# Cross attention over the head axis: minima and sums shared out anew, and a level search with seven candidates a step

### What is the reference?

```python
Q = _split_heads(query @ Wq + bq, B)            # B 8, S 256, 16 heads of 16
K = _split_heads(key @ Wk + bk, B)
V = _split_heads(value @ Wv + bv, B)
energy = jnp.einsum('bhqd,bhkd->bhqk', Q, K) / scale
energy = jnp.where(mask == 0, NEG_INF, energy)
attention = jax.nn.softmax(energy, axis=1)      # over the heads
x = jnp.einsum('bhqk,bhkd->bhqd', attention, V)
return x.transpose(0, 2, 1, 3).reshape(B, -1, D_MODEL) @ Wo + bo
```

### Which lines change?

In l3x the minimum is subtracted from all heads by VectorE, and the multiplies and subtractions of VectorE take two heads at a time. TensorE sums heads 0 to 7 with the identity as weight into a bank of PSUM of its own (`ps_sum`), VectorE the other eight. The keys are no longer spread into a tile padded with zeros: the scores are matmuls on 32 rows, and those of two heads alternate between two banks. GpSimd no longer copies x and the context; TensorE reads them in place. The loops over batches are unrolled. In l2f the search takes 10 steps of three bits with seven candidates.

```diff
-    STEPS, TRIES = 15, 3
-    BITS = 2 * STEPS
+    STEPS, TRIES = 10, 7
+    BITS = 3 * STEPS
...
-        reached, count = sb("reached", [P, TRIES, E, NT]), sb("count", [P, TRIES, E], BF16)
+        reached, count = sb("reached", [P, TRIES, E, NT], BF16), sb("count", [P, TRIES, E], BF16)
...
-                for j in range(TRIES):
-                    dve.tensor_tensor(reached[:, j, :, :], s, per_e(cand[:, j, :].bitcast(F32)), ALU.is_ge)
+                dve.tensor_tensor(reached[:, :, :, :], s.unsqueeze(1).to_broadcast([P, TRIES, E, NT]),
+                                  cand[:, :, :].bitcast(F32).unsqueeze(3).to_broadcast([P, TRIES, E, NT]), ALU.is_ge)
...
-        qt, kt = sb("qt", [P, NQ, S]), sb("kt", [P, NQ, PC, S])
+        qt, kt = sb("qt", [P, NQ, S]), sb("kt", [P, NQ, S])
...
-            def less_low(b, par):
-                pool.wait_ge(low_done, b + 1)
-                for h in range(HEADS - TAIL):
-                    at = e[par][:, h, :, :]
-                    pool.tensor_tensor(at, at, low[:, :, :], ALU.subtract).then_inc(sub_done, 1)
...
-                for h in range(HEADS):
-                    pe.wait_ge(s_taken, b * HEADS + h + 1)
+                for n in range(PAIRS):
+                    heads = (2 * n, 2 * n + 1)
+                    for h in heads:
+                        at = b * HEADS + h
+                        if at >= 2:
+                            pe.wait_ge(s_taken, at - 1)
                     for k in range(QT):
-                        mm = pe.matmul(ps_s[h % 2][:, k, :], kt[:, h // PC, h % PC, k * P:(k + 1) * P], qt[:, h // PC, :],
-                                       start=True, stop=True)
-                    mm.then_inc(s_done, 1)
+                        for h in heads:
+                            rows = slice(h % PC * SL, (h % PC + 1) * SL)
+                            mm = pe.matmul(ps_s[(b * HEADS + h) % 2][:, k, :], kt[rows, h // PC, k * P:(k + 1) * P], qt[rows, h // PC, :],
+                                           start=True, stop=True)
+                            if k == QT - 1:
+                                mm.then_inc(s_done, 1)
...
-                for j in range(PC):
-                    h = n * PC + j
-                    pe.wait_ge(prob_done, b * HEADS + h + 1)
-                    for k in range(QT):
+                for k in range(QT):
+                    for j in range(PC):
+                        h = n * PC + j
                         mm = pe.matmul(out[j * SL:(j + 1) * SL, 0, :], v[par][:, k, h, :], e[par][:, h, k, :], start=False,
                                        stop=k == QT - 1, skip_group_check=True)
...
+            def add(b, par, n):
+
+                if n == 0 and b:
+                    pe.wait_ge(sum_taken, b)
+                pe.wait_ge(exp_done, b * HEADS + 2 * n + 2)
+                for h in (2 * n, 2 * n + 1):
+                    mm = pe.matmul(ps_sum[:, :, :].rearrange("p k s -> p (k s)"), core.ident[:, :],
+                                   e[par][:, h, :, :].rearrange("p k s -> p (k s)"), start=h == 0, stop=h == 2 * ON_PE - 1)
...
-                        dve.tensor_tensor(at, at, share[:, :, :], ALU.mult).then_inc(prob_done, 1)
...
+                        dve.tensor_tensor(now, now, share[:, :, :].unsqueeze(1).to_broadcast(wide), ALU.mult).then_inc(prob_done, 1)
+                    elif kind == "sub":
+                        dve.tensor_tensor(then, then, low[:, :, :].unsqueeze(1).to_broadcast(wide), ALU.subtract).then_inc(sub_done, 1)
...
-            dve.memset(kt[:, :, :, :], 0.0)
-            dve.drain().then_inc(tables_ready, 1)
```

More of the change, by code:

```diff
@@ L2386, in _ @@
             pe.wait_ge(consts, 1)
-            with pe.Fori(0, STEPS) as k:
+            for k in range(STEPS):
                 pe.wait_ge(cnt_done, k + 1)
@@ L2494, in _ @@
             for j in range(TRIES):
-                dve.memset(bits[:, j, :], (j + 1) << (BITS - 2))
+                dve.memset(bits[:, j, :], (j + 1) << (BITS - 3))
             dve.wait_ge(expd, 1)
@@ L2503, in _ @@
             s = by_e[:, :, :]
-            with dve.Fori(0, STEPS) as k:
+            for k in range(STEPS):
                 dve.tensor_tensor(cand[:, :, :], cut[:, :].unsqueeze(1).to_broadcast([P, TRIES, E]), bits[:, :, :], ALU.bitwise_or)
                 dve.drain()
-                for j in range(TRIES):
-                    dve.tensor_tensor(reached[:, j, :, :], s, per_e(cand[:, j, :].bitcast(F32)), ALU.is_ge)
+                dve.tensor_tensor(reached[:, :, :, :], s.unsqueeze(1).to_broadcast([P, TRIES, E, NT]),
+                                  cand[:, :, :].bitcast(F32).unsqueeze(3).to_broadcast([P, TRIES, E, NT]), ALU.is_ge)
                 dve.drain()
@@ L2514, in _ @@
                 dve.wait_ge(tot_done, k + 1)
-                dve.scalar_tensor_tensor(step[:, :, :], ps_count.rearrange("p (j e) -> p j e", e=E), CAP - 0.5,
-                                         bits[:, 0, :].unsqueeze(1).to_broadcast([P, TRIES, E]), ALU.is_gt, ALU.mult)
+                dve.scalar_tensor_tensor(step[:, :, :], ps_count.rearrange("p (j e) -> p j e", e=E), CAP - 0.5, bits[:, :, :],
+                                         ALU.is_gt, ALU.mult)
                 dve.drain()
[L2519 to L2522, removed]
+                dve.tensor_reduce(gain[:, :], step[:, :, :].rearrange("p j e -> p e j"), AX.X, ALU.max)
+                if k + 1 < STEPS:
+                    dve.tensor_scalar(bits[:, :, :], bits[:, :, :], 0.125, None, ALU.mult)
                 dve.drain()
@@ L2624, in l3_cross_stage @@
     D, SL, PC, NQ, SCALE = 16, 32, 4, 4, 0.25
-    TAIL = 4
+    PAIRS = HEADS // 2
     with ExitStack() as ctx:
@@ L2633, in l3_cross_stage @@
         unif = [sb(f"unif{i}", [P, QT, S]) for i in range(2)]
-        xb, xt, ct = sb("xb", [P, QT, DM]), sb("xt", [P, FC, S]), sb("ct", [P, FC, S])
-        qt, kt = sb("qt", [P, NQ, S]), sb("kt", [P, NQ, PC, S])
+        xt = sb("xt", [P, FC, S])
+        qt, kt = sb("qt", [P, NQ, S]), sb("kt", [P, NQ, S])
         v = [sb(f"v{i}", [P, QT, HEADS, SL]) for i in range(2)]
@@ L2646, in l3_cross_stage @@
         ps_y = ps("ps_y", [P, QT, DM])
-        mask_loaded, mask_begun, mask_used = sem("mask_loaded"), sem("mask_begun"), sem("mask_used")
+        ps_sum = ps("ps_sum", [P, QT, S])
+        ON_PE = 4
+        sum_done, sum_taken = sem("sum_done"), sem("sum_taken")
+        mask_loaded, mask_used = sem("mask_loaded"), sem("mask_used")
         tables_ready, mask_made = sem("tables_ready"), sem("mask_made")
-        xb_ready, proj_done, proj_taken = sem("xb_ready"), sem("proj_done"), sem("proj_taken")
-        s_done, s_taken, low_done, exp_done = sem("s_done"), sem("s_taken"), sem("low_done"), sem("exp_done")
-        sub_done, own_sub_done = sem("sub_done"), sem("own_sub_done")
+        proj_done, proj_taken = sem("proj_done"), sem("proj_taken")
+        s_done, s_taken, exp_done = sem("s_done"), sem("s_taken"), sem("exp_done")
+        sub_done = sem("sub_done")
         prob_done, pv_done, o_taken = sem("prob_done"), sem("pv_done"), sem("o_taken")
@@ L2655, in l3_cross_stage @@
         NG = len(groups)
[L2657 to L2671, removed]
+        SECOND = [("project", 0), ("project", 1), ("project", 2), ("values", 0), ("add", 0), ("project", 3), ("add", 1), ("values", 1),
+                  ("add", 2), ("project", 4), ("add", 3), ("values", 2), ("values", 3), ("project", 5)]
+        at = (14.4, 15.6, 17.4, 19.5, 20.5, 21, 22, 23, 24, 25, 26, 27, 29.5, 31)
+        second = [(t, *item) for t, item in zip(at, SECOND) if item[0] != "add"]
+        copies = [(0.7 * (h + 1), "copy", h) for h in range(HEADS)]
+        exps = [(19.5 + 0.6 * h, "exp", h) for h in range(HEADS)]
+        mins = [(1.4 * (n + 1), "min", n) for n in range(1, PAIRS)]
+        probs = [(1.2 * n, "prob", n) for n in range(PAIRS)]
+        subs = [(16 + n, "sub", n) for n in range(PAIRS)]
+        sums = [(25 + n, "sum", n) for n in range(ON_PE + 1, PAIRS)] + [(40, "share", 0)]
         def turns(eng, turn):
[L2675 to L2678, removed]
+            for b in range(B):
                 turn(b, b % 2, B - 1 - b)
@@ L2686, in _ @@
                 prefetch(core, sp, after, len(core.stages))
-            with sp.Fori(0, B) as b:
+            for b in range(B):
                 sp.wait_ge(mask_used, b + 1)
@@ L2692, in _ @@
         def _(pool):
[L2693 to L2699, removed]
             def masks(b, par):
                 pool.wait_ge(mask_loaded, b * 16 + 16)
-                pool.wait_ge(pv_done, (b + 1) * NQ)
-                pool.sem_inc(mask_begun, 1)
+                if b >= 2:
+                    pool.wait_ge(pv_done, (b - 1) * NQ)
                 pool.tensor_scalar(unif[par][:, :, :], mask_i[:, :, :], 0.0, 1.0 / HEADS, ALU.is_equal, ALU.mult)
@@ L2728, in _ @@
             pool.sem_inc(mask_used, 1)
[L2729 to L2733, removed]
+            for b in range(B):
+                masks(b, b % 2)
```

(116 more changed lines are left out.)

10 lines of the change are left out of this document (removed).

### What does the profiler show before the change?

One profiled execution on the slowest core, in us unless ns is written; L12 is line 12 of the kernel. 1 busy time (PEld: TensorE's weight loads), 2 busy tenths in 40 slices (PEclk: granted clock), 3 DMA queues, 4 the chain that ended last, 5 costly groups with the idle time before them and its releaser, 6 DMA issues. The chain is left out here.

```text
span 3574.4 us, 53791 instructions
## 1 busy us (share of the span) xinstructions
PE 2828.8 (79%) x16648; PEld 2019.1 (56%) x16648; DVE 1969.3 (55%) x6469; ACT 1477.3 (41%) x3999; POOL 699.6 (20%) x631
## 2 busy tenths in 40 slices
PE   7999779779579999689477599588466787789865
PEld 5777556579457777455255377355344465556532
DVE  3444456410345445456688455477453564898974
ACT  4566445312236555255211144255211444554523
POOL 0000144100010000232000322332023331553420
PEclk9999989855789999899698799799777899899985
DMA  2000064113210000443100443443312641000000
GB/s 93 1 0 0 15 128 77 30 76 141 77 49 1 1 1 1 71 55 46 40 0 0 78 58 51 52 57 46 137 45 45 98 64 19 7 3 6 3 0 24
DMA packets 103662, 151.73 MB, mean 42 GB/s; under 512 B 23304, under 2 KB 88672, under 8 KB 98432
## 3 DMA queue, kind: packets, MB, share of 16 engines
q1 hardware_dynamic: 95595, 143.35, 19.6%
q0 software_dynamic: 3072, 4.20, 0.7%
q10 hardware_dynamic: 4756, 1.38, 0.3%
HBM read 76.12 MB, written 8.49 MB: 24 GB/s over the span
## 5 line engine op out<-in xcount | busy, mean ns | idle before, releaser
L2713 POOL TENSOR_TENSOR l3x_e<-l3x_e,l3x_low 128x512 f32<-128x512 f32 x96 | 162.9, 1731 | 137.8 <-DVEq L2902 137.8
L668 DVE CUSTOM_DVE_ANT_0 l1a_s_sb<-l1a_ps_s,causal 128x128 f32<-128x128 f32 (+1 forms) x256 | 81.5, 355 | 154.0 <-PE l1a_ps_s L484 150.5
L602 ACT ACTIVATE l1a_p_sb<-l1a_s_sb,l1a_row_min 128x128 f32<-128x128 f32 (+1 forms) x256 | 114.3, 447 | 97.6 <-DVE l1a_row_min L668 97.4
L658 DVE TENSOR_TENSOR l0a_s_sb<-l0a_s_sb,causal 128x128 f32<-128x128 f32 x256 | 63.4, 289 | 154.5 <-ACT l0a_s_sb L591 154.5
L1292 DVE CUSTOM_DVE_ANT_0 arena<-l1x_ps_s,l1x_nbias 128x256 f32<-128x256 f32 x256 | 95.3, 422 | 88.6 <-PE l1x_ps_s L1127 87.3
L2781 PE MATMUL l3x_ps_o<-l3x_e,l3x_v 128*32 128x256 f32 x512 | 100.4, 431 | 52.0 <-DVE l3x_e L2875 51.9
L2875 DVE TENSOR_TENSOR l3x_e<-l3x_e,l3x_share 128x512 f32<-128x512 f32 x128 | 140.2, 1151 | 0.8
L1292 DVE CUSTOM_DVE_ANT_0 arena<-l0x_ps_s,l0x_nbias 128x256 f32<-128x256 f32 x256 | 95.1, 421 | 80.9 <-PE l0x_ps_s L1127 80.0
L2898 DVE TENSOR_TENSOR arena<-l3x_e,arena 128x1024 f32<-128x1024 f32 x96 | 120.2, 1252 | 35.2 <-ACT l3x_e L2838 25.3
L2766 PE MATMUL l3x_ps_s<-l3x_qt,l3x_kt 128*128 128x256 f32 x512 | 120.6, 397 | 5.8 <-ACT l3x_v L2821 5.8
L600 ACT ACTIVATE l0a_p_sb<-l0a_s_sb 128x128 f32<-128x128 f32 (+1 forms) x256 | 90.7, 355 | 76.7 <-DVE l0a_s_sb L658 76.7
(11 more groups left out here) (739 smaller groups left out, 7697.2 us busy)
## 6 DMA issues: line engine op xcount, KB each, us to landing
l0f_w<-in_l0f_w_first SPq DMA_DIRECT2D x16, 1024.0 KB, 6.6
l0f_w<-in_l0f_w_second SPq DMA_DIRECT2D x8, 1024.0 KB, 5.7
l0x_kt<-l0x_k_part SPq DMA_DIRECT2D x48, 128.0 KB, 4.5
l0x_qt<-l0x_q_part SPq DMA_DIRECT2D x48, 128.0 KB, 4.6
l1x_kt<-l1x_k_part SPq DMA_DIRECT2D x48, 128.0 KB, 4.8
l1x_qt<-l1x_q_part SPq DMA_DIRECT2D x48, 128.0 KB, 4.9
l2a_kt<-l2a_k_part SPq DMA_DIRECT2D x48, 128.0 KB, 4.8
l2a_qt<-l2a_q_part SPq DMA_DIRECT2D x48, 128.0 KB, 5.1
```

What stands on the lines that cost most here:

```text
L602: last = act.activation(to, src, ACT.Exp, scale=-1.0, bias=row_min[:, h % RING, i:i + 1], accum_out=row_sum[:, h % RING, i:i + 1])
L2713: pool.tensor_tensor(at, at, low[:, :, :], ALU.subtract).then_inc(sub_done, 1)
```

### How long did it take before?

| | us |
|---|---|
| time, median of 3 runs | 3581.89 (3578.1 to 3587.9) |
| the profiled execution: its time, its span | 3576.14, 3574.4 |
| TensorE busy, VectorE busy, ScalarE busy, GpSimd busy | 2828.8, 1969.3, 1477.3, 699.6 |
| 3150 to 3200, inside l3x: TensorE, VectorE, ScalarE, GpSimd busy of 50 | 47.17, 45.08, 27.97, 20.71 |
| VectorE's 32 subtractions in l3x (L2889), mean of one | 1.719 |
| ScalarE's 128 exponentials in l3x (L2845), mean of one | 0.620 |

### What was predicted before the run?

VectorE was taken to bound l3x (45.1 of 50 us busy), TensorE close behind. Savings of 21 us over seven turns, 14 in the prologue and 11 in the level search sum to 46 us: 3536 us, range 3490 to 3565.

### Did it help?

The edit cost 0.6% of the run time.

The changed kernel takes 3603.77 us (median of 4 runs, 3600.11 to 3608.33); the kernel before, beside it, 3582.22 us. The ratio is 1.006 (95% interval 1.004 to 1.0079): slower by 21.6 us, where 46 us less were forecast.

What follows compares the result with a forecast made beforehand.

Steps and rivals of the forecast that it cites:

- VectorE's work: In l3x, VectorE's operations per batch were to take some 42 us where it had 48.7.
- The adds on TensorE: In l3x, eight identity matmuls of 512 columns a batch were to cost TensorE 0.93 us each, 7.4 us together.
- The overlap of the row strips: In l3x, scores on distinct row strips were to overlap as column strips do, giving back about the adds' 7.4 us.
- the first leg of the loop: In an l3x turn, residual add and statistics 1.6 us, multiplies and minima 20, first subtraction and exponentials 2.7.
- The last leg: In an l3x turn, adds, values, projections and output on TensorE were to take about 27 us.
- seven turns: In l3x, a turn of 51 us was to save 3 us, over seven turns 21 us.
- The way to end slower: In l3x, scores do not overlap and adds lengthen TensorE's work: 58 us a turn, 3595 us; chance of slower 0.02.
- The prologue: Before the l3x turns, most of a 10.8 us wait for zeroing kt and slow GpSimd subtractions go: about 14 us saved.
- The level search: In l2f, ten steps with 7 candidates at 4.0 us replace 15 of 3.4 us: 11 us less.

### Why was the prediction wrong?

**The main cause.** The change takes work from VectorE and GpSimd, but adds time to TensorE, and in the changed kernel TensorE's chain sets the turn of the last cross attention: 61.3 us instead of 54.2. One part is the identity matmuls that sum eight heads. With them alone taken out the turn fell to 51.3 us and the kernel from 3603.8 to 3544.2 us, 38 us faster than the kernel before; of the three parts it is the largest single one. The other two are in how the scores are made. On 32 rows TensorE's clock falls to the 1.2 GHz level, for the scores and for the query projection behind them: with 128 rows and nothing else altered the granted clock stood at 1.00, and the kernel took 3569.1 us. In pairs, the scores wait until both banks are copied: one head at a time it took 3574.9 us. With all three undone it took 3488.2 us, a turn of 43.9 us paced by VectorE; so once the adds were out, the scores were worth another 56.1 us, about as much as the adds (59.6). The kernels with scores on 128 rows sum four heads into each score. They show where the time goes, and are not kernels to use.

**VectorE's work: right in direction, 3.6 us too high.** 42 us a batch were forecast where 49 had been. It was 38.4 us busy. With GpSimd silent, a multiply of two heads takes 1216 ns, where one head had taken 1151 on average. The forecast read that average as the time beside GpSimd's subtractions. It mixes two cases: in one turn of the kernel before, eight multiplies almost all beside them took 11.34 us, 1.42 each, and one without them 0.69.

**The adds on TensorE: size right, place too cheap.** 0.93 us each was forecast; two take 1.88 to 1.98 us. The forecast let a saving of about as much on the scores pay for them. The scores took 8.9 us more instead, and without the adds and their waits the turn is 10.0 us shorter.

**The overlap of the row strips: right, but not cashed in.** Four score matmuls take 1.13 us at the full clock, against 1.97 us on 128 rows: 1.7 times as fast. The Trainium skill, "TensorE: Matmul & The Clock Gate", "Measured speedup vs the span model", has 3.07 times for four row tiles. Here two run at once, and no run has four. The gain went to the wait for ScalarE's two copies (1.23 us a pair) and to the halved clock (2.07 us for the same four). 16 heads took 23.7 us instead of 14.8.

**The step that failed: the first leg of the loop.** The forecast closed a loop: residual add and statistics 1.6 us, multiplies and minima 20, first subtraction and exponentials 2.7, then 27 us on TensorE; 51 us in all. The last leg held: from the first add (3221.36 us) to the next residual add (3248.12 us) are 26.8 us. The first, from one residual add to the first identity matmul, was to take 24.3 us and took 34.6 (3186.80 to 3221.36). It had been counted along VectorE alone. On TensorE the same stretch holds the scores with a wait after every pair, transposes and query projection at the low clock (8.4 us from 3209.79 to 3218.22, where the kernel with scores on 128 rows needs 5.0), and the first values. ScalarE takes the exponentials only after it has copied the query projection, so these came late too. The 10.3 us of this leg are the turn's whole miss: 61.3 us measured against 51. VectorE's wait of 13.7 us for the exponentials of heads 8 to 11 lies in the last leg, which had the adds in its 27 us. The forecast also counted seven turns, and only five have the full length; the loss of 33.7 us in this attention is those five and a prologue that gained nothing.

**The way to end slower: near in time by luck, wrong in mechanism.** It had scores without overlap, adds on top and 58 us a turn, 3595 us. Its own terms do not give that time: 3.8 us more over seven turns are 27 us, against 25 us saved in the prologue and the level search, about 3584 us. The adds were there. The scores did overlap, and were slow for the two other reasons: the wait for both banks and the low clock.

**The prologue: a term that was not there.** 14 us were to be saved by dropping the zeroing of the keys and GpSimd's subtractions. From the last statistics of the stage before to the first residual add it took 127.0 us before and 128.4 after. TensorE's wait of 10.8 us ended at the zeroing, but that took only 3.47 us, and most of the wait is the change of stage: 8.46 us of it are still there, now ended by GpSimd. The first batch's subtractions took 9.2 us on VectorE, where GpSimd's had taken 20.4, but its scores took 24.4 us instead of 14.6, and nearly used that up.

**The level search: right.** 11 us less were forecast at 4.0 us a step; the step takes 3.88 us, and the routed block (l2f) that holds the search became 11.0 us shorter.

### What carries over to other kernels?

Before work is moved to an engine, walk the turn once along each engine, in its own order, with its waits: here VectorE was 90% busy and TensorE 47 of 54 us, and a gain on the first was bought with 10 us on the second. When two heads share a pair of PSUM banks and wait for both, TensorE can no longer fill one bank while the other is copied; let each wait for its own. A matmul that uses a quarter of the rows may overlap with its neighbour and still be slower, so look at the granted clock in the stretch, and in the one behind it, before the gain is booked.

### What did the runs show of the hardware that was not expected?

TensorE's clock did not follow how busy the engine was. With scores on 32 rows it was busy 17.83 of 19.60 us (91%) at a clock of 0.58; with scores on 128 rows and a wait after every pair, 13.54 of 18.00 us (75%) at 1.00. Matmuls on 128 rows put between those on 32 rows, 18.04 of 20.40 us (88%), also gave 1.00. The Trainium skill, "TensorE: Matmul & The Clock Gate", "What's actually happening", says that the gate is set by how busy TensorE has been recently. The busy share in the records does not put these runs in order. What sets them apart is whether matmuls on 128 rows are among the scores. Why that matters stays open, and 64 rows were not tried.

Values of four heads whose matmuls follow each other on four column strips take 1.07 us per eight. In the kernel before, where each strip had its two matmuls one after the other, the same eight took 1.85 us.

The stage ahead of l3x, whose code is the same, took 251.0 us before, and 258.5, 258.7, 259.0 and 258.2 us in the changed kernel, the one with single heads, the one with matmuls in the waits, and the one without adds. The kernel before with its scores in pairs, which has the old code of every stage up to there, took 254.3 us, so part of the difference may be scatter. At the start of that stage, in the changed kernel, ScalarE waits 12.58 us instead of 8.90 us for a transfer of keys (`l3a_kt<-l3a_k_part`). No run was made on its cause; it stays open, and it is 7.5 of the 30.3 us between the two profiled executions.
